# A third bank for turned tokens, one bias load for four tiles, a fetch ahead of the gathers, idle products on both sides of the token table, and tile 2's rows inside the table's chain

**Profiler page.** One profiled execution on the slowest core, in us unless ns is written; L12 is line 12 of the kernel. 1 busy time (PEld: TensorE's weight loads), 2 busy tenths in 40 slices (PEclk: granted clock), 3 DMA queues, 4 the chain that ended last, 5 costly groups with the idle time before them and its releaser, 6 DMA issues.

```text
span 326.6 us, 8824 instructions
## 1 busy us (share of the span) xinstructions
PE 298.0 (91%) x3080; PEld 231.5 (71%) x3080; DVE 237.6 (73%) x648; ACT 186.4 (57%) x524; POOL 170.0 (52%) x164
## 2 busy tenths in 40 slices
PE   8999899989516889999999999999999999999990
PEld 7666335989514577888888888888888888877760
DVE  4897896596478599788888888888755556565541
ACT  4656687768935195666666767676535353534430
POOL 6346930489702444645365655457467466455333
PEclk9999999999655899999999999999999999999997
DMA  7500000112649487878487878764354454353311
GB/s 226 187 2 1 1 0 1 34 64 98 227 126 283 92 293 185 251 163 247 130 249 160 248 160 236 166 194 84 64 89 76 85 83 74 59 67 64 66 18 12
DMA packets 36651, 39.70 MB, mean 122 GB/s; under 512 B 8625, under 2 KB 33280, under 8 KB 36608
## 3 DMA queue, kind: packets, MB, share of 16 engines
q1 hardware_dynamic: 29632, 29.68, 31.2%
q0 software_dynamic: 6976, 9.46, 17.2%
HBM read 29.95 MB, written 9.18 MB: 120 GB/s over the span
## 4 chain that ended last, share of the span: by engine, by line
PE 68%; DVE 12%; DMA 11%; issue 4%; ACT 2%; POOL 2%; POOLq 1%; SPq 0%
PE ps L1010 16%; DMA out<-xt,idx 9%; PE ps L995 8%; PE ps L999 8%; PE ps L997 8%; PE ps L1011 8%; PE ps L809 5%; PE ps L949 2%; PE ps L793 2%; PE ps L875 2%; PE ps L943 2%; DMA cst<-const 2%; PE ps L826 1%; PE ps L836 1%; DVE wt L1302 1%
## 5 line engine op out<-in xcount | busy, mean ns | idle before, releaser
L745 ACT ACTIVATE fb<-ps,b1t 128x128 f32<-128x128 f32 (+7 forms) x312 | 81.9, 374 | 82.5 <-issue 80.8
L1010 PE MATMUL ps<-wt,fb 128*128 x312 | 117.0, 379 | 0.0
L995 PE MATMUL ps<-fb,wt 128*128 128x128 f16 (+7 forms) x624 | 114.3, 214 | 2.4 <-DVE fb L1454 2.4
L999 PE MATMUL ps<-fb,wt 128*128 128x128 f16 (+7 forms) x624 | 114.3, 214 | 0.0
L997 PE MATMUL ps<-fb,wt 128*128 128x128 f16 (+7 forms) x624 | 114.2, 214 | 0.0
L585 POOL DMA_INDIRECT out<-xt,idx x39 | 65.5, 1679 | 84.2 <-DMA out<-xt,idx 49.0
L1011 PE MATMUL ps<-wt,fb 128*128 x312 | 85.0, 272 | 0.0
L995 PEld LDWEIGHTS ps<-fb,wt 128*128 x624 | 61.0, 98 | 32.6 <-issue 2.8
L573 POOL DMA_INDIRECT fb<-xn_rows,idx x39 | 52.1, 1336 | 33.9 <-DVE idx L1419 15.6
L997 PEld LDWEIGHTS ps<-fb,wt 128*128 x624 | 60.4, 98 | 3.3
L999 PEld LDWEIGHTS ps<-fb,wt 128*128 x624 | 60.4, 98 | 0.0
(11 more groups left out here) (210 smaller groups left out, 397.0 us busy)
## 6 DMA issues: line engine op xcount, KB each, us to landing
wt<-w SPq DMA_DIRECT2D x32, 512.0 KB, 5.2
b2t<-b SPq DMA_DIRECT2D x39, 128.0 KB, 3.6
xn_rows<-wt SPq DMA_DIRECT2D x8, 264.0 KB, 3.0
out<-xt SPq DMA_DIRECT2D x8, 256.0 KB, 2.1
xt<-x_tok SPq DMA_DIRECT2D x4, 256.0 KB, 4.5
xt<-x_tok SPq DMA_DIRECT2D x2, 512.0 KB, 7.6
b1t<-params SPq DMA_DIRECT2D x39, 4.0 KB, 2.6
fb<-xn_rows,idx POOLq DMA_INDIRECT x39, 3.4
```

The source lines that it names most:

```text
L745: a = nc.scalar.activation(hid[:, s, f * P:f * P + ROWS[n]], h_ps(s)[:, f * P:f * P + ROWS[n]], ACT.Gelu_apprx_tanh, bias=b1t[:, n % NBIAS ...
L995: pe.matmul(dst, hi, xT[:, s, c * P:c * P + rows], start=(c == 0 and f % 4 == 0), stop=False, skip_group_check=True)
L999: m = pe.matmul(dst, lo, xT[:, s, c * P:c * P + rows], start=False, stop=(c == DC - 1), skip_group_check=True)
L1010: pe.matmul(y_ps(s), hhi[:, s, f * P:(f + 1) * P], w, start=(f == 0), stop=False)
```

**Timings so far.**

| | before |
|---|---|
| time, median of 3 (lowest to highest) | 328.56 us (327.34 to 329.04) |
| profiled execution: time / span | 328.4 us / 326.6 us |
| PE busy in the span | 298.0 us (91%) |
| DVE, ACT, POOL busy | 237.6, 186.4, 170.0 us |
| PE busy, 75 to 85 us | 9.26 of 10.00 us, clock 0.97 |
| PE busy, 85 to 95 us | 3.06 of 10.00 us, clock 0.50 |
| PE busy, 95 to 105 us | 4.36 of 10.00 us, clock 0.50 |
| PE busy, 105 to 115 us | 8.91 of 10.00 us, clock 0.84 |
| PE busy, 115 to 125 us | 8.69 of 10.00 us, clock 1.00 |
| PE busy, 125 to 285 us | 160.00 of 160.00 us, clock 1.00 |

**Computes.**

```python
x = x + conv_block(ln_c(x))            # gates, depthwise 3x3, FFT magnitude, sigmoid weights
t = to_tokens(x)                        # 2048 tokens x 256 channels
xt = ln_t(t)
S = sigmoid(xt @ Wg)                    # 256 x 8 experts
G, I = top_k(S, 2)
h = gelu(einsum('nd,edf->enf', xt, W1) + b1)     # 8 experts, 256 -> 1024
y = einsum('enf,efd->end', h, W2) + b2           # 1024 -> 256
t = t + sum over the two chosen experts of G * y
```

**Modification.** Turned tokens go round three PSUM banks instead of two, so `turn_t(b)` waits for the logits of image b-3 to be copied, not b-2. `turn_t(7)` is put ahead of `logits(6)`, and `taps(2)` ahead of the small products that wait for `small_ready` 3. Tiles 0 to 3 share one load of the two biases. GpSimd fetches 128 rows of the parameters into unused space by an indirect transfer before the first gather, and waits for it. 12 idle products stand before the token table and 18 behind it, where 16 stood behind it. In `places`, the gates of tiles 0 and 1 and the rows of tile 2 come ahead of the last three operations. The diff, cut:

```diff
@@ -245,11 +245,12 @@
         found = sb("found", [P, TCOL])
+        own_row = sb("own_row", [P, 1], I32)
...
-        TAP_BANK, TURN_BANK, FIELD_BANK = [6, 7, 2, 3, 6, 7, 2, 3], [6, 7], 4
+        TAP_BANK, TURN_BANK, FIELD_BANK = [6, 7, 2, 3, 6, 7, 2, 3], [6, 7, 2], 4
         xT_ps = ps[:, 0, 0:256]
...
@@ -375,6 +377,10 @@
+        def bias_load(i):
+
+            return max(i - (MADE_FIRST - 1), 0)
+
         def cut(t, n):
@@ -443,12 +449,13 @@
                 e = sp.snap(tile_expert, min_val=0, max_val=E - 1)
-                if i >= NBIAS:
+                if bias_load(i) >= NBIAS:
                     sp.wait_ge(y_done, i - NBIAS + 1)
-                sp.dma_start(b1t[:, i % NBIAS, :], params[:, bass.ds(e * FC + PAR["b1e"].start, FC)])\
-                    .then_inc(bias_in[i % NBIAS], 16)
-                sp.dma_start(b2t[:, i % NBIAS, :], b2[0:1, bass.ds(e * C, C)].broadcast_to([P, C]))\
-                    .then_inc(bias_in[i % NBIAS], 16)
+                at = bias_load(i) % NBIAS
+                sp.dma_start(b1t[:, at, :], params[:, bass.ds(e * FC + PAR["b1e"].start, FC)])\
+                    .then_inc(bias_in[at], 16)
+                sp.dma_start(b2t[:, at, :], b2[0:1, bass.ds(e * C, C)].broadcast_to([P, C]))\
+                    .then_inc(bias_in[at], 16)
@@ -466,8 +473,7 @@
                 load(h)
-            for i in range(NBIAS):
-                biases(i)
+            biases(0)
             sp.wait_ge(xT_mm, 2)
@@ -487,6 +493,7 @@
             nc.gpsimd.memset(minus_half[:, :], -0.5)
+            nc.gpsimd.iota(own_row[:, :], [[0, 1]], base=0, channel_multiplier=1)
             nc.gpsimd.iota(iota_wide, [[1, P], [0, QUART]], base=0, channel_multiplier=0,
@@ -558,8 +565,13 @@
+            pool.wait_ge(spare_set, 32)
+            pool.wait_ge(lg_done, B)
+            nc.gpsimd.indirect_dma_start(
+                out=view(UNROLL * XC - NPAR, NPAR), out_offset=None, in_=params,
+                in_offset=bass.IndirectOffsetOnAxis(ap=own_row[:, 0:1].bitcast(U32), axis=0)).then_inc(own_in, 16)
             pool.wait_ge(table_done, 1)
-            pool.wait_ge(spare_set, 32)
+            pool.wait_ge(own_in, 16)
             pool.wait_ge(t_out, 16 * B)
@@ -691,7 +703,7 @@
                     act.wait_ge(lg_mm, b - 1)
-                nc.scalar.activation(tT[:, b % 2, :, :], ps[:, TURN_BANK[b % 2], :].rearrange("p (a n) -> p a n", a=HALVES),
+                nc.scalar.activation(tT[:, b % 2, :, :], ps[:, TURN_BANK[b % 3], :].rearrange("p (a n) -> p a n", a=HALVES),
                                      ACT.Copy).then_inc(tT_done, 1)
@@ -737,13 +749,13 @@
                     split_hi(h)
-                act.wait_ge(bias_in[n % NBIAS], 32 * (n // NBIAS + 1))
+                act.wait_ge(bias_in[bias_load(n) % NBIAS], 32 * (bias_load(n) // NBIAS + 1))
                 act.wait_ge(l1_mm, n + 1)
...
                     a = nc.scalar.activation(hid[:, s, f * P:f * P + ROWS[n]], h_ps(s)[:, f * P:f * P + ROWS[n]],
-                                             ACT.Gelu_apprx_tanh, bias=b1t[:, n % NBIAS, f:f + 1],
+                                             ACT.Gelu_apprx_tanh, bias=b1t[:, bias_load(n) % NBIAS, f:f + 1],
                                              scale=1.0 / (XS * WS))
@@ -858,12 +870,12 @@
-                if b >= 2:
-                    pe.wait_ge(lg_done, b - 1)
+                if b >= 3:
+                    pe.wait_ge(lg_done, b - 2)
                 pe.wait_ge(t_done, b + 1)
...
                     for k in range(2):
-                        m = pe.transpose(ps[:, TURN_BANK[b % 2], (2 * a + k) * P:(2 * a + k + 1) * P],
+                        m = pe.transpose(ps[:, TURN_BANK[b % 3], (2 * a + k) * P:(2 * a + k + 1) * P],
                                          xln_tok[:, 2 * b + k, a * P:(a + 1) * P], ident)
@@ -872,18 +884,19 @@
                     for a in range(HALVES):
-                        m = pe.matmul(ps[:, TURN_BANK[b % 2], k * E:(k + 1) * E], tT[:, b % 2, a, k * P:(k + 1) * P],
+                        m = pe.matmul(ps[:, TURN_BANK[b % 3], k * E:(k + 1) * E], tT[:, b % 2, a, k * P:(k + 1) * P],
                                       wgc[:, a, :], start=(k == 0 and a == 0), stop=(a == HALVES - 1), skip_group_check=True)
...
             taps(1)
+            taps(2)
             pe.wait_ge(small_ready, 3)
...
                       par[0:1, PAR["bpwrow"]], start=False, stop=True).then_inc(small_mm, 1)
-            for u in range(2, 5):
+            for u in range(3, 5):
                 taps(u)
@@ -905,13 +918,15 @@
                     pe.wait_ge(shift_done, 6)
+                if u == 4:
+                    pe.wait_ge(shift_done, 7)
                 turn_t(u - 2)
...
             logits(B - 3)
+            turn_t(B - 1)
             logits(B - 2)
-            turn_t(B - 1)
             logits(B - 1)
@@ -936,11 +951,15 @@
+            def idle_halves(n):
+
+                for k in range(n):
+                    pe.matmul(ps[:, 3, :], c16[:, C16["ones"]], c16[:, 0:512], start=True, stop=True)
+
+            idle_halves(12)
             token_table()
-
-
-            for k in range(16):
-                pe.matmul(ps[:, 3, :], c16[:, C16["ones"]], c16[:, 0:512], start=True, stop=True)
+            idle_halves(18)
+
             def turn(n):
...
@@ -1418,6 +1437,20 @@
                                    op0=ALU.add, op1=ALU.add).then_inc(table_done, 1)
+            def gate_of(n):
+
+                q = slice(0, ROWS[n])
+                v.tensor_tensor_reduce(out=owner[q, n, :], in0=xg[q, n % UNROLL, C:XC], in1=owner[q, n, :],
+                                       scale=1.0 / (WS * HS), scalar=0.0, op0=ALU.mult, op1=ALU.add,
+                                       accum_out=gates[q, n:n + 1]).then_inc(gate_read, 1)
+
+            def rows_T(n):
+                dve.wait_ge(xThi_done, n + 1)
+                if n >= 2:
+                    gate_of(n)
+                at = xT[:, n % 2, :]
+                v.tensor_tensor(out=cut(at[:, C:2 * C], n), in0=cut(xT_ps, n), in1=cut(at[:, 0:C], n), op=ALU.subtract).then_inc(xT_done, 1)
+
             def places():
@@ -1434,24 +1467,13 @@
                 link(v.tensor_tensor(out=texpl, in0=texpl, in1=by_tile(nth), op=ALU.mult))
+                for n in range(2):
+                    gate_of(n)
+                rows_T(2)
                 link(v.tensor_tensor(out=texpf[:, :, :], in0=texpf[:, :, :], in1=texpl, op=ALU.add))
...
                     .then_inc(table_done, 1)
-
-            def gate_of(n):
-
-                q = slice(0, ROWS[n])
-                v.tensor_tensor_reduce(out=owner[q, n, :], in0=xg[q, n % UNROLL, C:XC], in1=owner[q, n, :],
-                                       scale=1.0 / (WS * HS), scalar=0.0, op0=ALU.mult, op1=ALU.add,
-                                       accum_out=gates[q, n:n + 1]).then_inc(gate_read, 1)
-
-            def rows_T(n):
-                dve.wait_ge(xThi_done, n + 1)
-                if n >= 2:
-                    gate_of(n)
-                at = xT[:, n % 2, :]
-                v.tensor_tensor(out=cut(at[:, C:2 * C], n), in0=cut(xT_ps, n), in1=cut(at[:, 0:C], n), op=ALU.subtract).then_inc(xT_done, 1)
@@ -1459,9 +1481,6 @@
             places()
-            for n in range(2):
-                gate_of(n)
-            rows_T(2)
...
```

More of the change, by code:

```diff
@@ L272, in build @@
         xn_out = sem("xn_out")
+        own_in = sem("own_in")
         hi_done = sem("hi_done")
@@ L1294, in t_logits @@
                 return v.tensor_copy(lg[:, 2 * b:2 * b + 2, :],
-                                     ps[:, TURN_BANK[b % 2], 0:2 * E].rearrange("p (k e) -> p k e", k=2)).then_inc(lg_done, 1)
+                                     ps[:, TURN_BANK[b % 3], 0:2 * E].rearrange("p (k e) -> p k e", k=2)).then_inc(lg_done, 1)
             def gated_rows(b):
@@ L1479, in scaled @@
                 dve.wait_ge(l2_mm, n + 1)
-                dve.wait_ge(bias_in[n % NBIAS], 32 * (n // NBIAS + 1))
+                dve.wait_ge(bias_in[bias_load(n) % NBIAS], 32 * (bias_load(n) // NBIAS + 1))
                 if n == 0:
@@ L1485, in scaled @@
                 q = slice(0, ROWS[n])
-                v.scalar_tensor_tensor(out=yb[q, n % NYB, :], in0=b2t[q, n % NBIAS, :], scalar=WS * HS, in1=y_ps(s)[q, C:2 * C],
+                v.scalar_tensor_tensor(out=yb[q, n % NYB, :], in0=b2t[q, bias_load(n) % NBIAS, :], scalar=WS * HS, in1=y_ps(s)[q, C:2 * C],
                                        op0=ALU.mult, op1=ALU.add).then_inc(ylo_done, 1)
```

**Forecast.** The prediction took TensorE, busy without a gap at full clock from about 125 us, as the bound; savings before it, 0.5 + 0.5 + 0.4 - 0.2 + 0.9 = 2.1 us, turn 328.56 into about 326.4 us, range 324.5 to 328.6.

**After the run.** New time over old: 0.9916, so faster.

| | before | after |
|---|---|---|
| time, median of 8 runs (lowest to highest) | 328.62 us (326.83 to 332.22) | 326.07 us (325.10 to 327.24) |
| ratio of the times, 95% interval | | 0.9916 [0.9886, 0.9945] |
| profiled execution: time / span | 328.4 / 326.6 us | 327.24 / 325.4 us |
| PE busy in the span | 298.0 us (91%) | 302.5 us (93%) |

The profiled execution after is the longest of its eight, so one trace against the other shows 1.2 us where the medians differ by 2.55. The 4.5 us of added PE time are mostly idle products.

What follows compares the result with a forecast made beforehand.

Steps and rivals of the forecast that it cites:

- Taps: Before the small products: filling TensorE's 1.52 us idle time also makes those products about 1.1 us later, so 0 counted.
- Logits: In the head: waits of 0.46 us for a bank and 0.40 us of ScalarE go; 0.5 us counted.
- Token table: Its 32 products, taking 2.87 us, would at full clock end with the masks, about 0.5 us earlier.
- The forecast's own slower way: Clock falls while TensorE waits for masks, 18 products at half clock outlast the rows' arrival: about 329.8 us; slower end 0.08.
- Gather: First gather, 1.95 us to issue: fetch ahead may warm little; with three fewer bias loads 0.4 us counted.
- the products behind: Behind the token table: 18 idle products may come out late for the first rows, so 0.2 us taken back.
- Tile 2: TensorE's 1.31 us wait for its rows: three operations of places move behind them, ScalarE's copy then limits; 0.9 us counted.
- Time saved before about 125 us reaches the end, and nothing else does: From about 125 us on TensorE is busy without a gap at full clock, so only time saved earlier shortens the kernel.

**Why the forecast held, and which of its terms did not.**

The forecast was 326.4 us (its sum comes to 326.46) for a measured 326.07. That the number fits is in part luck: it was added up from terms that were off in both directions, 2.1 us counted for 1.6 found in the traces, and from one sentence on the end of the kernel that doesn't hold, while the medians differ by 2.55.

**The main cause.** The gain comes from the third bank with the earlier last transposes, and by the medians it is kept to the end in full only together with the single bias load. In the trace TensorE reaches the turn of tile 4 2.34 us earlier, and 1.30 of that are the third bank and the earlier last transposes: the last logits start 1.30 us earlier counted from the first taps. Put into the kernel before alone, these two give the same start within 0.02 us; with the bank undone 0.75 us of it goes, with the order undone 0.4. The time agrees for the bank: without it the ratio goes from 0.9916 [0.9886, 0.9945] to 0.9974 [0.9935, 1.0014], and on one chip the median was 327.84 us without it, against 326.32 and 326.34 in two kernels that have it. With four bias loads put back the ratio is 0.9976 [0.9946, 1.0006], and with the bank and the order as the only change 0.9983 [0.9949, 1.0017]. With four loads put back and the fetch left out it is 0.9952 [0.9917, 0.9987], so part of the gain stays without the single load.

**Taps: 0 counted, 0 found.** With a third image's taps ahead of the small products, the 1.52 us that TensorE had stood before these went, the products came 0.8 us later, and VectorE copied the first logits 39.51 us after the first taps instead of 39.52.

**Logits: 0.5 us counted, 1.30 found.** The mechanism was right, its size wrong: the forecast priced one bank wait of 0.46 us, and ScalarE's delay of 0.40, and gave back some for ScalarE's rows of image 3. A bank wait of 0.53 us at image 2 was passed over, and ScalarE's rows gave nothing back. The wait in the trace before:

```profile
70.45 0.66 PE L866 MATMUL ps<-cst,wt 128*128 128x128 f32 x4 [0.53 <-DVE lg L1294]
```

The three waits make 1.39 us, near the 1.30. A further 0.57 us is the clock: from the start of the last eight products to VectorE's copy of them it took 1.90 us before and 1.33 after. In both traces TensorE's granted clock falls to its lower level, 1.2 GHz, at this place. The same products took TensorE 1.06 us in the kernel with the bank and the order alone and 1.88 us in the one with the idle products as before, though the bank and the order of the transposes are those of the kernel after in both; so this part of the trace's gain is one execution's, not the change's.

The Trainium skill, TensorE: Matmul & The Clock Gate, section "What's actually happening", says that the point at which the clock changes varies by about half a microsecond either way. That it varies agrees with these traces: the same eight products took from 1.06 to 1.88 us.

**Token table: 0.5 us counted, 0 found.** The forecast let the table run at full clock. It took 2.88 us after 2.87: the idle products ahead raised the clock to 1.00 by 96 us, TensorE waited 3.2 us for the masks, and the clock fell to 0.57 and 0.50 under the table. The forecast's own slower way, a clock that falls during this wait so that the 18 products behind the table end after the first rows have arrived, named this fall, and it came, but not at its price, a time 3.4 us above the forecast: the VectorE chain that was to end 1 us later did not come, and the products ran until 107.24 where the first rows' transfer had ended at about 105.4. With ten products tile 0 turned 1.25 us sooner after the token numbers, of which 0.94 us is left at tile 4.

**Gather: 0.4 us counted, less 0.2 for the products behind; 0.3 found.** The net is near, its two parts are not. The fetch takes 0.30 us off the first issue (2.52 to 2.22 us from the token numbers to its end), and with one bias load the rows land 3.5 us after the start of the issue instead of 4.9. From the token numbers to the landing that makes 4.0 us, against 5.5 with four loads and no fetch. The 18 products behind the table hide most of that: they cost 1.25 us against ten, where 0.2 was taken back.

The Trainium skill, DMA: Bandwidth & Descriptors, section "SWDGE vs HWDGE vs iDMA", says that each DMA engine serves the queues of GpSimd's transfers and of the other engines' in turn, which the landing of 4.9 us beside the bias loads against 3.5 us without agrees with.

**Tile 2: 0.9 us counted, 0 found.** The wait for its rows went from 1.31 to 0.35 us. But VectorE's work up to the rows of tile 3 is the same in another order, and it is the bound: TensorE got there early and waited 0.59 us. With tile 2's rows put back behind the chain that finds each tile's expert, tile 0's turn to tile 4's took 15.56 us, against 15.59.

**The end.** "Time saved before about 125 us reaches the end, and nothing else does" is the step that failed outright. The last work is a scatter-add that GpSimd issues, and each add waits for the one before it. How far the last add lags behind the last finished tile differs: 2.97 us before, 3.35 after, 5.97 in one execution with four bias loads, 6.44 in one without the fetch. In the one with four loads the last tile was finished 0.45 us earlier than after, and the span was 2.0 us longer. The adds also reach back to TensorE, as GpSimd issues the gathers of later tiles behind them: from tile 4's turn to the last finished tile it took 195.02 or 195.03 us in nine of eleven traces, but 195.73 after, where TensorE waited for rows, and 196.79 with two banks put back. In these two, an add before which the kernel drains GpSimd came 8.9 us behind the one before it, in the other nine at most 8.05. So the 2.34 us at tile 4 became 1.2 in the profiled execution (0.71 lost to late rows, 0.38 to a longer lag), a sum along TensorE alone isn't the time, and a single trace can't be set against a median.

**What stays open** is how four bias loads cost about 2 us by the ratios. The traces show the first rows 1.4 us later, and only 0.49 us of that at tile 4, counted from the token numbers. The lowest runs hardly differ (325.90 us with four loads, 325.13 with four loads and no fetch, 325.10 after); what differs is how many are long. Of the runs of kernels with the third bank, 1 of 49 with one load and 14 of 33 with four took over 328 us, with two runs set aside that were over 1.5% above the fastest of their kernel. The lag of the adds is the candidate: the two traces of over 328 us with a third bank are the two with lags of 5.97 and 6.44 us, the others have at most 3.57. In both the lag is there from the last add with a drain before it, which came 7.94 and 7.05 us behind the one before it, in the other nine traces 5.67 to 6.97. But one of the two has a single load, and neither the lag nor the drains were varied by themselves. The bank, too, is worth more in the medians (1.5 us on one chip) than the 0.93 us by which tile 4 moved without it.

**What to carry to other kernels.**

Before counting a saved wait, follow the engine that ended it: where that engine's own work only changed order, the wait comes back one step later. Where a serial chain of transfers ends the kernel, take its lag behind the busiest engine as a term of the sum, and judge gains of a per cent by many runs rather than by two traces. Where a buffer goes round three engines, price a spare one by all the waits on that ring (0.53 and 0.46 us here, of which 0.75 us came back without it), not by the last one listed.

**What the runs showed of the hardware.**

- The granted clock fell to 1.2 GHz while TensorE was at work: after, it was 0.81 from 84 to 85 us with PE busy throughout. The work there is the last 8-column products; TensorE had waited 0.78 us just before them and been busy 9.21 of the 10 us up to 85.

```profile
84.00:85.00 1.00, 1.00 (x8) 1.00 (x8) 0.00 (x0) 1.00 (x4) 0.88 (x2) 0.81 0.41 133
```

- The first indirect transfer of an execution cost GpSimd 0.30 us more, from the token numbers to the end of its issue, than one that followed a fetch (2.51 to 2.52 us in four kernels, 2.22 to 2.23 in seven).
- A chain of dependent scatter-adds came to its last add 2.2 to 6.4 us behind the last finished tile in seven executions with three banks, in which TensorE reached tile 4 within 0.82 us of each other.
